# The four sums of x for each pair are made by GpSimd in place of VectorE, from the third pair on

## What was changed

For pairs 2 to 7 the sums S3, S1, S2 and S4 are issued by GpSimd, as its last work, with the same waits on loads and on the low parts of the pair before. VectorE no longer issues them inside its pair loop. The sums of pairs 0 and 1 stay on VectorE.

```diff
@@ GpSimd
+            def s3(q):
+                pool.wait_ge(x_loaded["A11"], 16 * (q + 1))
+                pool.wait_ge(x_loaded["A21"], 16 * (q + 1))
+                if q >= 1:
+
+                    pool.wait_ge(x_lo_done["S3"], q)
+                nc.gpsimd.tensor_tensor(s_raw["S3"][:, :], x_raw["A11"][:, :], x_raw["A21"][:, :], ALU.subtract)\
+                  .then_inc(s_summed["S3"], 1)
+
+            def s1(q):
+                pool.wait_ge(x_loaded["A22"], 16 * (q + 1))
+                if q >= 1:
+                    pool.wait_ge(x_lo_done["S1"], q)
+                nc.gpsimd.tensor_tensor(s_raw["S1"][:, :], x_raw["A21"][:, :], x_raw["A22"][:, :], ALU.add)\
+                  .then_inc(s_summed["S1"], 1)
+
+            def s2(q):
+                pool.wait_ge(s_summed["S1"], q + 1)
+                if q >= 1:
+                    pool.wait_ge(x_lo_done["S2"], q)
+                nc.gpsimd.tensor_tensor(s_raw["S2"][:, :], s_raw["S1"][:, :], x_raw["A11"][:, :], ALU.subtract)\
+                  .then_inc(s_summed["S2"], 1)
+
+            def s4(q):
+                pool.wait_ge(x_loaded["A12"], 16 * (q + 1))
+                pool.wait_ge(s_summed["S2"], q + 1)
+                if q >= 1:
+                    pool.wait_ge(x_lo_done["S4"], q)
+                nc.gpsimd.tensor_tensor(s_raw["S4"][:, :], x_raw["A12"][:, :], s_raw["S2"][:, :], ALU.subtract)\
+                  .then_inc(s_summed["S4"], 1)
...
+            for q in range(2, PAIRS):
+                s3(q)
+                s1(q)
+                s2(q)
+                s4(q)
@@ VectorE, in the loop over pairs
                 add_p6(q)
                 if q + 1 < PAIRS:
                     lo_x("A12", q + 1)
-                    s3(q + 1)
-                    s1(q + 1)
                 add_p5(q)
                 lo_g(q)
                 if q + 1 < PAIRS:
-                    s2(q + 1)
-                    s4(q + 1)
                     lo_x("S2", q + 1)
                     lo_x("S1", q + 1)
                 add_22(q)
```

## The program it belongs to

```python
def _L0_cond_ref(x, language_ids, W, Wr, A, B):
    ...
    base = jnp.einsum('btd,od->bto', x, W)
    ...
    logits = logits + bias[:, None, :]
    topw, topi = jax.lax.top_k(logits, TOP_K)
    weights = jax.nn.softmax(topw, axis=-1)
    gates = jnp.sum(jax.nn.one_hot(topi, E, dtype=weights.dtype) * weights[..., None], axis=-2)
    h = jnp.einsum('btd,erd->bter', x, A)
    lora_out = jnp.einsum('bter,bte,eor->bto', h, gates, B)
    return base + SCALING * lora_out

def _L0_ffn_ref(x, lora_A, lora_B, W, bias, lora_weights):
    h = jnp.einsum('bsd,nrd->nbsr', x, lora_A)
    coef = (SCALE * lora_weights)[:, None, None]
    lora_out = jnp.einsum('nbsr,nor->bso', h, lora_B * coef)
    base = jnp.einsum('bsd,od->bso', x, W) + bias
    return base + lora_out

x = x + _L0_ffn_ref(_L0_cond_ref(x, ...), ...)
```

## Where the time went without the edit

| | before |
|---|---|
| time, median of 3 runs | 317.55 us (316.87 to 317.84) |
| time of the profiled execution | 317.94 us |
| its span | 316.1 us |
| TensorE matmul busy | 310.6 us (98%) |
| VectorE busy | 218.4 us (69%) |
| ScalarE busy | 110.0 us (35%) |
| GpSimd busy | 16.9 us (5%), none of it after 98.1 us |
| granted TensorE clock | 1.0 of full |
| load of one block of x, 256 KB, issue to landing | 4.1 us (median) |

### One profiled run, no edit

One profiled execution on the slowest core, in us unless ns is written; L12 is line 12 of the kernel. 1 busy time (PEld: TensorE's weight loads), 2 busy tenths in 40 slices (PEclk: granted clock), 3 DMA queues, 4 the chain that ended last, 5 costly groups with the idle time before them and its releaser, 6 DMA issues.

```text
span 316.1 us, 4152 instructions
## 1 busy us (share of the span) xinstructions
PE 310.6 (98%) x1484; PEld 260.4 (82%) x1484; DVE 218.4 (69%) x470; ACT 110.0 (35%) x192; POOL 16.9 (5%) x15
## 2 busy tenths in 40 slices
PE   7999999999999999999999999999999999999995
PEld 5878888788888898888988988888888898898884
DVE  3759999998987879978358538808826834862631
ACT  4694747565463544323013203203201311320000
POOL 0137000031101000000000000000000000000000
PEclk9999999999999999999999999999999999999999
DMA  7945206103007326371443154064054143310011
GB/s 283 411 175 178 85 2 201 66 11 122 2 14 255 125 57 220 96 245 59 138 135 130 50 196 155 2 232 166 2 200 152 49 127 138 135 66 33 34 61 74
DMA packets 18390, 38.58 MB, mean 122 GB/s; under 512 B 3010, under 2 KB 4034, under 8 KB 18370
## 3 DMA queue, kind: packets, MB, share of 16 engines
q1 hardware_dynamic: 18368, 38.32, 34.9%
q10 hardware_dynamic: 2, 0.00, 0.0%
HBM read 29.93 MB, written 8.39 MB: 121 GB/s over the span
## 4 chain that ended last, share of the span: by engine, by line
PE 97%; DMA 1%; DVE 0%; ACT 0%; issue 0%
PE ps L1496 48%; PE ps L1359 26%; PE ps L1479 9%; PE ps L1507 2%; PE ps L1506 2%; PE ps L1505 2%; PE ps L1299 2%; PE ps L1308 1%; PE ps L1305 1%; DMA lora<-in_lora_ab 1%; PE ps L1322 1%; PE ps L1330 1%; PE ps L1326 1%; PE ps L1516 1%; DVE x_nat L1006 0%; ACT af_hi L434 0%
## 5 line engine op out<-in xcount | busy, mean ns | idle before, releaser
L1006 DVE TENSOR_TENSOR x_nat<-ps,x_nat 128x512 f32<-128x512 f32 x56 | 38.6, 691 | 73.0 <-PE ps L1507 61.4
L1496 PE MATMUL ps<-diff,x_S 128*128 128x512 f32 x288 | 68.6, 393 | 0.0
L1496 PEld LDWEIGHTS ps<-diff,x_S 128*128 128x128 f32 x288 | 53.5, 188 | 11.0
L1496 PE MATMUL ps<-direct,x_A 128*128 128x512 f32 x192 | 44.8, 389 | 0.0
L1496 PEld LDWEIGHTS ps<-direct,x_A 128*128 128x128 f32 x192 | 36.0, 188 | 7.5
L606 ACT ACTIVATE x_S<-raw_S 128x512 fp32r<-128x512 f32 x32 | 19.2, 627 | 59.8 <-PE ps L1496 44.2
L1479 PEld LDWEIGHTS ps<-aw,raw_A 128*128 128x128 f32 x256 | 30.7, 190 | 0.5
L1479 PE MATMUL ps<-aw,raw_A 128*128 128x136 f32 x256 | 30.9, 279 | 0.0
L1359 PE MATMUL ps<-U_hi,diff 128*128 128x512 f32 x96 | 30.5, 389 | 0.0
L606 ACT ACTIVATE x_A<-raw_A 128x512 fp32r<-128x512 f32 x16 | 9.9, 628 | 41.9 <-PE ps L1496 41.9
L1496 PE MATMUL ps<-direct,x_S 128*128 128x512 f32 x96 | 23.7, 396 | 0.0
(11 more groups left out here) (167 smaller groups left out, 488.2 us busy)
## 6 DMA issues: line engine op xcount, KB each, us to landing
raw_A<-in_xt SPq DMA_DIRECT2D x32, 256.0 KB, 4.1
x_nat<-in_xn SPq DMA_DIRECT2D x16, 512.0 KB, 4.1
out_t<-x_nat SPq DMA_DIRECT2D x32, 256.0 KB, 2.1
f_raw<-in_ffn_w SPq DMA_DIRECT2D x8, 512.0 KB, 7.6
V_raw<-in_w_blocks SPq DMA_DIRECT2D x12, 256.0 KB, 3.4
raw<-in_w_blocks SPq DMA_DIRECT2D x5, 512.0 KB, 5.5
lora<-in_lora_ab SPq DMA_DIRECT2D x2, 512.0 KB, 4.4
X_raw<-in_w_blocks SPq DMA_DIRECT2D x4, 256.0 KB, 4.2
```

What stands on the lines that cost most here:

```text
L1006: nc.vector.tensor_tensor(quarter, ps[:, 3 * (q % 2) + bank, :], quarter, add).then_inc(done, 1)
L1496: ins = nc.tensor.matmul(dst, x[:, i, c, :], right(RIGHT[name], c, j), start=(first and n == 0), stop=(n == 3 * KH - 1), skip_group_check= ...
```

## Timing with the edit

New time over old: 1.0312, so slower.

The changed kernel takes 326.7 us (median, 325.8 to 327.93 in 4 runs) beside 317.28 us for the kernel before (316.87 to 317.84 in 4 runs): a ratio of 1.0312, with a 95% interval from 1.0284 to 1.034. By the medians it is 9.4 us slower. The profiled execution took 325.8 us, the fastest of the four; its span is 324.0 us against 316.1 us.

The account below looks back on a forecast made before the run. TensorE was taken to bound the stage. A 1.7 us delay against 0.55 us slack gave 0.8 to 1.2 us idle per pair, 5 to 7 us over six pairs: 323.8 us, range 318.8 to 326.5 us.

Parts of the forecast that it names:

- the four sums off VectorE would bring nothing: Pairs 2 to 7: taking four 0.68 us sums per pair off VectorE is worth nothing, as it idles waiting for products.
- GpSimd would start the sums near the end of the pair before: A21 load issued at 232.62 us, median landing 4.1 us: first sum near 236.7, S3, S1 and S2 until about 240.7.
- a VectorE operation with both inputs in SBUF is held until GpSimd's operation ends: GpSimd operations of 1.32 us hold S4's low part to 240.7 us, then the router's first two-input step to 242.7 us.
- the doubt: Counter-case: the router's small 128x16 operations slip past GpSimd, delay stays within 0.55 us, time 317.6 us.
- the slack is 0.55 us: Between the end of P1's addition, 243.85 us, and TensorE's weight load for P6, 244.40 us: 0.55 us of slack.
- The term that failed: Router ahead of P1's addition 1.7 us late: 0.8 to 1.2 us new TensorE idle per pair, 5 to 7 over six.

## Looking back

### Why the prediction was right in its direction and too small in its size

The kernel took 326.7 us where 323.8 us had been forecast, with a range from 318.8 to 326.5 us. The main cause of the 9.4 us over the kernel before: GpSimd's sums of x run while VectorE goes through the router, hold its operations there, and so delay its addition of P1, for which TensorE waits before P6, as both use one PSUM bank. This happened in six pairs, those during which GpSimd makes the sums of the next pair. With GpSimd's sums put off until the router was done, and nothing else altered, the kernel took 316.8 us beside 316.7 us for the kernel before; with four GpSimd operations of the same size per pair added to the kernel before, their results unused, it took 326.0 us.

- That the four sums off VectorE would bring nothing: right. With the sums put off, where the holds did no harm, VectorE's busy time fell from 218.4 to 212.8 us and the time stayed that of before. (In the changed kernel it reads 216.5 us, since time in which an operation is held counts as busy.)
- That GpSimd would start the sums near the end of the pair before, about when its loads land: right for five of the six pairs, where they started 1.3 to 2.0 us ahead of the pair's first matmul; from the kernel before, 2.5 us had been worked out. In the first of the six they started 1.84 us behind it.
- That a VectorE operation with both inputs in SBUF is held until GpSimd's operation ends: right where GpSimd's started first, and it holds for the router's small ones too, which had been the doubt: a `hit` step of 128x16 elements took 1.17 us instead of 0.18 us. The Trainium skill, page "SBUF — State Buffer", section "SBUF: two separate sides", calls the pair of ports that the two engines share an exclusive lock, taken for a whole instruction by whichever starts first, and names operations with two SBUF inputs against a GpSimd operation that reads SBUF. The traces agree: the low part of S4 went from 0.68 to 1.62 us behind a GpSimd sum, while an addition that reads PSUM and SBUF took its 0.69 us wholly within one (216.08 us, the sum from 215.52 to 216.82 us, in the kernel with the addition of P1 moved ahead of the router).
- That the slack is 0.55 us, from the end of the addition of P1 to TensorE's first weight load for P6: right. In each of the six pairs the addition's lateness less 0.55 us is the pair's loss to within 0.05 us. With this addition moved ahead of the router the kernel took 317.3 us; in the first pair, where steps of the router were still held and the gates were as late as in the changed kernel, P6 did not wait. So it is the addition that TensorE waits for.
- The term that failed: that the addition would be about 1.7 us late in every pair, and so, less the slack, "0.8 to 1.2 us of new TensorE idle per pair, over six pairs 5 to 7 us". It took one pair, the fifth, as the measure of all six. In the first pair the addition was 3.38 us late and 2.78 us were lost, which the rows of the fifth could not show. There the load of A21 was issued only 3.1 us ahead of the pair's first matmul (6.6 us in the fifth), so GpSimd's four sums fell on the router itself, and four of its steps were held, for 3.4 us in all. The trace of the kernel before had both numbers:

```profile
133.06 1.17 SPq L376 DMA_DIRECT2D raw_A<-in_xt  x2
...
136.17 5.60 PE L1496 MATMUL ps<-direct,x_A 128*128 128x512 f32 x24
```

- The same term was a little small for the other five pairs too: the addition was 1.47 to 2.06 us late in them, and they lost 0.90 to 1.48 us, 6.25 us together, where 4 to 6 us had been forecast for five. With 2.8 us for the first pair and 0.8 to 1.2 us for the other five the sum would have been 6.8 to 8.8 us, and the time 324.4 to 326.4 us; the measured pairs give 9.03 us.
- Not all of a pair's loss is idle time of TensorE: over the six pairs 7.2 us are, and 1.8 us are longer busy time of its matmuls. After a wait P6 begins together with its first weight load (both at 223.97 us) where the load had run 0.22 us ahead, and takes 5.75 us where it takes 5.61 us. The loss counted from the weight load, lateness less 0.55 us, has both parts in it.

### What to carry to other kernels

Before work moves from VectorE to an idle GpSimd, look at what VectorE does at the time when GpSimd will run, not at how busy either is. Here each operation of VectorE with two SBUF inputs that started behind a GpSimd sum of 1.3 us was held until that sum ended, however small it was itself, and the router's chain of small dependent steps paid again for every sum that it met. Work out the slack of the next thing that the bounding engine waits for, in the first rounds of the loop as well as in a settled one; here one wait more, which put GpSimd's sums behind that point, took the whole loss away, and won nothing over the kernel before, as TensorE bounds both.

### What the runs showed of the hardware that was not expected

- The price of a hold did not grow with the size of what was held: steps of 0.17 us were made 0.85 to 1.26 us long by GpSimd operations of 1.3 us, so held for up to 1.1 us, and a low part 32 times their size, 0.68 us when alone, took 1.81 us at the most, so was held for up to 1.1 us too.
- An operation that reads a single SBUF tensor is not held: a maximum over 128x16 elements took 0.17 us in the midst of a GpSimd sum (139.72 us in the changed kernel), and the two-input step right after it took 0.94 us.
- It goes both ways: a GpSimd sum that met an earlier VectorE operation took 1.67 us instead of 1.29 us. With the sums put off behind the router that was the rule for two of the four (S3 and S2, means of 1.67 and 1.62 us).
